# Dense blocks in halves between the weighings of the y stages, joint rows' old sums by one gather, late rows with the place innermost

**Profile.** One profiled execution on the slowest core, in us unless ns is written; L12 is line 12 of the kernel. 1 busy time (PEld: TensorE's weight loads), 2 busy tenths in 40 slices (PEclk: granted clock), 3 DMA queues, 4 the chain that ended last, 5 costly groups with the idle time before them and its releaser, 6 DMA issues.

```text
span 1297.9 us, 11796 instructions
## 1 busy us (share of the span) xinstructions
PE 567.6 (44%) x2487; PEld 408.2 (31%) x2487; DVE 797.3 (61%) x1788; ACT 315.9 (24%) x599; POOL 937.2 (72%) x993
## 2 busy tenths in 40 slices
PE   1585565555555565423322224222333567455500
PEld 1343333323333332122222213222222467444500
DVE  6765444444554468978898987799766554332320
ACT  0243222222232223022222211233222223111100
POOL 6777777777777776757777777367777477777775
PEclk9997766777777776766666667666666555555555
DMA  1401111111111112123232220222211100000000
GB/s 27 69 14 21 20 27 27 27 27 27 27 27 27 27 28 56 49 70 95 88 96 88 98 95 13 68 88 88 73 44 43 40 12 11 12 11 11 11 12 8
DMA packets 52634, 55.33 MB, mean 43 GB/s; under 512 B 25978, under 2 KB 49282, under 8 KB 52610
## 3 DMA queue, kind: packets, MB, share of 16 engines
q1 hardware_dynamic: 21058, 39.25, 8.7%
q0 software_dynamic: 31392, 15.74, 7.4%
q10 hardware_dynamic: 160, 0.10, 0.0%
HBM read 26.41 MB, written 29.00 MB: 43 GB/s over the span
## 4 chain that ended last, share of the span: by engine, by line
POOL 41%; DVE 23%; issue 23%; PE 9%; ACT 1%; DMA 1%; DVEq 1%; POOLq 0%; ACTq 0%; SPq 0%
POOL x_ring L551 23%; POOL out_dram L645 12%; POOL y_ring L551 6%; DVE bank L1427 4%; PE bank L867 2%; DVE bank L1462 2%; PE bank L901 2%; DVE sc_out L1359 2%; DVE st L1435 1%; DVE mk L1458 1%; DVE sc_in L1485 1%; DVE j_parts L1451 1%; DVE cz L1450 1%; PE bank L851 1%; DVE rd L1551 1%
## 5 line engine op out<-in xcount | busy, mean ns | idle before, releaser
L551 POOL DMA_INDIRECT y_ring<-y_by_slot,si_ring x364 | 343.5, 944 | 147.1 <-issue 110.1
L645 POOL DMA_INDIRECT out_dram<-o_ring,di_ring x196 | 192.6, 983 | 72.1 <-issue 59.8
L551 POOL DMA_INDIRECT x_ring<-in_x_dram,di_ring x196 | 185.8, 948 | 60.6 <-issue 60.6
L551 POOL DMA_INDIRECT x_ring<-in_x_dram,si_ring x196 | 185.8, 948 | 59.7 <-issue 59.1
L1346 DVE SCALAR_TENSOR_TENSOR hits<-bank,src,place 128x197 f32<-128x197 f32 x196 | 75.1, 421 | 208.5 <-PE bank L694 205.5
L851 PE MATMUL bank<-ident,x1d 128*128 128x128 f32 x196 | 44.5, 384 | 261.9 <-DVE x1d L1438 256.0
L851 PEld LDWEIGHTS bank<-ident,x1d 128*128 128x128 f32 x196 | 35.5, 203 | 266.1 <-issue 256.0
L901 PE MATMUL bank<-wf,ZT 128*128 128x32 f32 x392 | 87.9, 392 | 17.9 <-ACT ZT L1173 17.9
L901 PEld LDWEIGHTS bank<-wf,ZT 128*128 128x128 f32 x392 | 88.1, 332 | 23.4 <-ACT ZT L1173 23.4
L714 PE MATMUL bank<-ident,x_ring 128*128 128x128 f32 x98 | 26.3, 409 | 125.9 <-DMA x_ring<-in_x_dram,si_ring 120.0
L867 PEld LDWEIGHTS bank<-wd,x1T 128*128 128x128 f32 x392 | 73.8, 261 | 3.7
(11 more groups left out here) (294 smaller groups left out, 1405.2 us busy)
## 6 DMA issues: line engine op xcount, KB each, us to landing
xin<-in_x_dram SPq DMA_DIRECT2D x13, 960.0 KB
out_dram<-od SPq DMA_DIRECT2D x13, 960.0 KB
y_early<-T SPq DMA_DIRECT2D x26, 224.0 KB, 2.1
y_by_slot<-T SPq DMA_DIRECT2D x26, 224.0 KB, 2.5
y_ring<-y_by_slot,si_ring POOLq DMA_INDIRECT x364, 2.4
x_ring<-in_x_dram,di_ring POOLq DMA_INDIRECT x196
x_ring<-in_x_dram,si_ring POOLq DMA_INDIRECT x196
out_dram<-o_ring,di_ring POOLq DMA_INDIRECT x196, 2.1
```

The lines of the kernel that those rows point to most:

```text
L551: nc.gpsimd.indirect_dma_start(out=ring, out_offset=None, in_=table, in_offset=bass.IndirectOffsetOnAxis(ap=idx[:, s, k:k + 1], axis=0)).t ...
L645: nc.gpsimd.indirect_dma_start(out=out[:, :], out_offset=bass.IndirectOffsetOnAxis(ap=di_ring[:, s, k:k + 1], axis=0), in_=o_ring[:, s, k, ...
```

**Old kernel.**

| | us |
|---|---|
| median of 3 runs (lowest, highest) | 1298.06 (1296.11, 1301.56) |
| profiled execution, its own time | 1299.71 |
| span of its trace | 1297.9 |
| GpSimd (POOL) busy | 937.2 (72%) |
| VectorE (DVE) busy | 797.3 (61%) |
| TensorE (PE) busy | 567.6 (44%) |
| ScalarE (ACT) busy | 315.9 (24%) |

**Computes.**

```python
msg = concatenate([x[dst], x[src] - x[dst]])
m = relu(relu(relu(msg @ W1 + b1) @ W2 + b2) @ W3 + b3) @ W4 + b4
x1 = layernorm(x + segment_sum(m, dst) / maximum(count, 1))
dinv = where(deg > 0, rsqrt(deg), 0)          # deg = segment_sum(edge_weight, dst)
w_hat = -dinv[dst] * edge_weight * dinv[src]
Tx1 = segment_sum(w_hat * x1[src], dst)
Tx2 = 2 * segment_sum(w_hat * Tx1[src], dst) - x1
out = layernorm(x1 + relu(x1 @ Wc[0] + Tx1 @ Wc[1] + Tx2 @ Wc[2] + bc))
```

**Change tried.** Stage 1 no longer picks the joint rows' old sums in every chunk (`pick_sum`). GpSimd gathers them once, by an index `j_i`, from the stored y2, in the middle of the early gathers of stage 2; `joint_y2` adds the carried part. The final stage's `pick_joints` now also picks the sums of stage 1 from `S`. The late rows are laid out with the place innermost. In stage 1 the first half of dense block 0 moves ahead of the weighing of chunk 1. Before stage 2 the sum of dense block 6 (`B_BOTH`) moves ahead of the joint rows and the late rows, on TensorE too. The dense blocks of stage 2 are written out instead of looped, in halves: `dense_norms` and `dense_next`, one after each weighing, with the order of ScalarE to match. `both` and `weigh` are otherwise as they were.

```diff
-        late_rows = T1[:, T - C:TJ, :].rearrange("p t f -> p (t f)")
-        picked = mk[:, :, :].rearrange("p f t -> p (f t)")[:, 0:NL * D].rearrange("p (l f) -> p l f", f=D)
+        late_rows = T1[:, T - C:TJ, :].rearrange("p t f -> p f t")
+        picked = mk[:, :, :].rearrange("p f t -> p (f t)")[:, 0:NL * D].rearrange("p (f l) -> p f l", f=D)
...
+            def y_early(table, joints=None):
                 for k in range(C):
+                    if k == joints:
+                        pool.wait_ge(s_y2, 16 * (2 * LOOPS + 1))
+                        nc.gpsimd.indirect_dma_start(
+                            out=j_row[:, :], out_offset=None, in_=y2_dram[:, :],
+                            in_offset=bass.IndirectOffsetOnAxis(ap=j_i[:, 0:1], axis=0)).then_inc(s_jg, 16)
...
-            y_early(e2_dram)
+            y_early(e2_dram, joints=7)
...
             carry(2)
+            dense(B_BOTH, BANKS, P, B_BOTH * 4)
             pe.wait_ge(v_j2, 1)
...
             late(1)
-            with pe.Fori(B_BOTH, NK) as k:
+            with pe.Fori(B_BOTH + 1, NK) as k:
...
-                    pick_sum(at, sums, cols, C)
...
+            def joint_y2():
+
+                dve.wait_ge(s_jg, 16)
+                dve.tensor_tensor(j_y2, j_row[:, :], j_sq[:, :], ALU.add).then_inc(v_j2, 1)
...
             weigh_first(at, 1)
+            dense_squares_1(0)
+            dense_x1(at, 0)
             weigh(at, 1, 1, 0, 1)
-            dense_between(at, 0)
+            dense_sum(at, 0, 0)
+            dense_centre(at, 1)
...
+            dense_sum(at, B_BOTH, B_BOTH * 4)
+            joint_y2()
             dve.wait_ge(v_j2, 1)
             add_late(at, 2)
             weigh_first(at, 2)
-            weigh(at, 1, 1, 0, 2)
-            dense_sum(at, B_BOTH, B_BOTH * 4)
             dense_centre(at, B_BOTH + 1)
-            dense_squares_1(B_BOTH + 1)
-            dense_squares_2(B_BOTH)
-            dense_x1(at, B_BOTH + 1)
-            dense_out(at, B_BOTH)
-            dense_sum(at, B_BOTH + 1, (B_BOTH + 1) * 4)
-            dense_centre(at, B_BOTH + 2)
...
-            with dve.Fori(0, C_BOTH - 1) as i:
-                at = Steps(i * K_C + base)
-                both(at, i, i + (B_BOTH + 2), 2)
...
+            def dense_norms(k):
+                dense_squares_1(k)
+                dense_squares_2(k - 1)
+                dense_x1(at, k)
+                dense_out(at, k - 1)
+
+            def dense_next(k):
+                dense_sum(at, k, k * 4)
+                if k < NK - 1:
+                    dense_centre(at, k + 1)
+                else:
+                    dense_centre(at, k + 1, TAILP, TAILR)
+
+            for c in (1, 3, 5):
+                k = B_BOTH + (c + 1) // 2
+                weigh(at, c, 1, c // 2, 2)
+                dense_norms(k)
+                weigh(at, c + 1, 0, c // 2, 2)
+                dense_next(k)
+            k = B_BOTH + 4
+            dense_norms(k)
+            weigh(at, 7, 1, 3, 2)
+            dense_next(k)
+            weigh(at, 8, 0, 3, 2)
+            dense_norms(k + 1)
+            weigh(at, 9, 1, 4, 2)
+            dense_next(k + 1)
+            dense_norms(k + 2)
+            weigh(at, 10, 0, 4, 2)
+            dense_next(k + 2)
+            weigh(at, 11, 1, 5, 2)
...
-                at.link(dve.tensor_tensor(cz[:, :, :], T1[:, cols, :], over_f(joint_ps[:, cols], C), ALU.mult))
...
+                two_picked = (cz[:, :, :], sqf[:, C:C2, :])
+                at.done(dve.tensor_tensor(two_picked[0], S[:, cols, :], over_f(joint_ps[:, cols], C), ALU.mult))
+                at.link(dve.tensor_tensor(two_picked[1], T1[:, cols, :], over_f(joint_ps[:, cols], C), ALU.mult))
+                for k in range(2):
+                    ins = dve.tensor_reduce(j_parts[:, k, :], two_picked[k].rearrange("p t f -> p f t"), AX, ALU.add)
```

More of the change, by code:

```diff
@@ L178, in build @@
         j_sq = sb("j_sq", [P, D])
-        j_s2 = sb("j_s2", [P, D])
+        j_row = sb("j_row", [P, D])
+        j_i = sb("j_i", [P, 1], I32)
         tailT = sb("tailT", [D, P])
@@ L241, in build @@
         nd2_ps = bank[5][:, T:2 * T]
-        late_ps = [bank[i][:, 0:NL * D] for i in range(4)]
+        late_ps = [bank[i][:, 0:NL * D].rearrange("p (f l) -> p f l", f=D) for i in range(4)]
         added_ps = bank[6][:, 0:C * D].rearrange("p (t f) -> p t f", f=D)
@@ L268, in build @@
         s_ge = sem("s_ge")
+        s_jg = sem("s_jg")
         s_e1 = sem("s_e1")
@@ L470, in _ @@
             sp.dma_start(e2_st[:, T - C:TJ, :], none).then_inc(s_zero, 16)
+            sp.dma_start(y2_st[:, T, :], zeros[:, 0:D]).then_inc(s_zero, 16)
             with sp.Fori(0, LAST) as c:
@@ L515, in _ @@
                 sp.dma_start(y2_st[:, t0:t1, :], T1[:, t0:t1, :]).then_inc(s_y2, 16)
+            sp.wait_ge(s_zero, 16 * 7)
             sp.wait_ge(v_j2, 1)
@@ L580, in _ @@
             x_chunk(LAST, 1, end=True)
-            def y_early(table):
+            def y_early(table, joints=None):
                 for k in range(C):
+                    if k == joints:
[3 more added lines that the diff above has]
+                            in_offset=bass.IndirectOffsetOnAxis(ap=j_i[:, 0:1], axis=0)).then_inc(s_jg, 16)
                     nc.gpsimd.indirect_dma_start(
@@ L604, in _ @@
             pool.wait_ge(v_slot, 1)
-            pool.wait_ge(s_zero, 16 * 6)
+            pool.wait_ge(s_zero, 16 * 7)
             pool.wait_ge(s_e1, 16 * LAST)
@@ L873, in _ @@
             carry(2)
+            dense(B_BOTH, BANKS, P, B_BOTH * 4)
             pe.wait_ge(v_j2, 1)
-            need(pe, a_dT, B_BOTH * 4)
-            need(pe, v_dh, B_BOTH * 4)
+            need(pe, a_dT, (B_BOTH + 1) * 4)
+            need(pe, v_dh, (B_BOTH + 1) * 4)
             late(1)
-            with pe.Fori(B_BOTH, NK) as k:
+            with pe.Fori(B_BOTH + 1, NK) as k:
                 dense(k, BANKS, P, k * 4)
@@ L1123, in _ @@
                 spread_mask(c, 1)
+                if c == 1:
+                    deviate_1(0)
+                    move_x1T(0)
                 keep_sums(c, 1)
-            deviate_1(0)
-            move_x1T(0)
             with act.Fori(0, B_BOTH - 1) as i:
@@ L1138, in _, with squares, deviations @@
             nc.scalar.copy(S[:, T - C + LAST2:T, :], out_2[:, :, 1:3].rearrange("p f t -> p t f")).then_inc(a_S_end, 1)
+            move_x1T(B_BOTH * 4)
             act.wait_ge(s_y2, 16 * (2 * LOOPS + 2))
             act.wait_ge(s_e2, 16 * LAST)
-            for c in range(2):
-                spread_mask(c, 2)
-                keep_sums(c, 2)
[L1145 to L1152, removed]
+            def squares(k):
+                square_2(k - 1)
+                square_1(k)
+            def deviations(k):
+                deviate_1(k)
+                deviate_2(k - 1)
+            spread_mask(0, 2)
+            keep_sums(0, 2)
+            spread_mask(1, 2)
+            for c in (1, 3, 5):
+                k = B_BOTH + (c + 1) // 2
+                squares(k)
+                keep_sums(c, 2)
+                spread_mask(c + 1, 2)
+                deviations(k)
+                move_x1T(k * 4)
+                keep_sums(c + 1, 2)
+                spread_mask(c + 2, 2)
+            k = B_BOTH + 4
+            squares(k)
+            deviations(k)
+            move_x1T(k * 4)
+            keep_sums(7, 2)
+            spread_mask(8, 2)
+            squares(k + 1)
+            keep_sums(8, 2)
+            spread_mask(9, 2)
+            deviations(k + 1)
+            move_x1T((k + 1) * 4)
+            keep_sums(9, 2)
+            spread_mask(10, 2)
+            squares(k + 2)
+            deviations(k + 2)
+            move_x1T((k + 2) * 4)
+            keep_sums(10, 2)
+            spread_mask(11, 2)
+            keep_sums(11, 2)
             square_2(NK - 1)
@@ L1424, in _ @@
             link(dve.tensor_tensor(j_scat[:, :], tmp[:, 4:5], tmp[:, 2:3], ALU.add))
+            link(dve.tensor_scalar(tmp[:, 3:4], tmp[:, 0:1], float(TJ), -1.0, ALU.mult, ALU.add))
+            link(dve.tensor_tensor(tmp[:, 3:4], tmp[:, 3:4], tmp[:, 1:2], ALU.add))
+            link(dve.tensor_tensor(tmp[:, 3:4], tmp[:, 3:4], zero_at[:, :], ALU.subtract))
+            link(dve.tensor_scalar(tmp[:, 2:3], tmp[:, 1:2], 0.0, None, ALU.is_gt))
+            link(dve.tensor_tensor(tmp[:, 3:4], tmp[:, 3:4], tmp[:, 2:3], ALU.mult))
+            link(dve.tensor_tensor(j_i[:, :], tmp[:, 3:4], zero_at[:, :], ALU.add))
             def norm_sum(at, rows, of, n, pn=P):
@@ L1446, in spread @@
                 return a.rearrange("p (o t) -> p o t", o=1).broadcast_to([P, D, n])
[L1448 to L1452, removed]
             def add_late(at, stage):
@@ L1457, in add_late @@
                     dve.wait_ge(t_late, (stage - 1) * C + k + 1)
-                    dve.tensor_tensor(picked, late_ps[k % 4].rearrange("p (l f) -> p l f", f=D),
-                                      late_at[:, k, :].rearrange("p (l o) -> p l o", o=1).broadcast_to([P, NL, D]),
```

(52 more changed lines are left out.)

**Effect.** The edit saved 2.3% of the run time.

The changed kernel took 1267.93 us (median of 4 runs, 1267.32 to 1270.19) against 1298.67 us for the kernel before (4 runs): 30.7 us less, a ratio of 0.977 with a 95% interval of 0.974 to 0.979. The profiled execution's span went from 1297.9 to 1266.0 us.

A forecast was written before the change was run, and what follows sets the result against it. GpSimd was taken to set the pace, with row gathers every 1.25 us and scatters at 1.29 us. Gains of 3 (stage 1), 21.7 (stage 2) and 4 (ahead of scatters) gave about 28 us, so 1270 us, range 1258 to 1286.

The forecast's parts named there:

- two waits of GpSimd for VectorE: GpSimd standing for VectorE's weighings: 21.7 us in stage 2, about 7 us in stage 1; both expected to go.
- The stage 2 wait: Stage 2 gathers, begun at 773.4 us, stand 21.7 us until VectorE weighs chunk 2; expected to go whole.
- The start of the y2 gathers: Stage 2's first gathers put at 770 us instead of 773.4, behind a new chain of store, joint gather and store.
- stage 1's wait: About 7 us of GpSimd waiting in stage 1, expected to go, with only 3 us coming through to stage 2.
- The way to a slower kernel: Joint gather, block 6 and store queue badly, y2 gathers start 35 us later: 1305 us; slower by over 0.5%: 0.04.
- The wait ahead of the scatters: GpSimd's wait between the stage 2 gathers and the scatters: was 12 us, should be 8.
- The premise that failed: Dropped old sums (about 2 us a chunk, stage 1) and a late-row reduction a third shorter give slack GpSimd cannot use.
- the part put at nothing: VectorE's lighter work, from old sums dropped and a shorter late-row reduction: no term in the forecast sum.
- The final stage: Picking both joint sums there costs 1.5 us a chunk, hidden behind scatters of 18 us.

**Why the prediction was right.**

**The main cause.** The prediction said that GpSimd's row gathers and scatters set the end, that two waits of GpSimd for VectorE would go, and that this is nearly the whole gain. The measured 30.7 us are that: the wait in stage 2 for the weighing of chunk 2 fell from 21.66 to 0.30 us, the one in stage 1 from 7.36 to 0.31 us, and the one ahead of the first scatter from 11.37 to 5.59 us, while GpSimd's busy time stayed at 938 us. VectorE had run a block and a half of dense work between two weighings, which left 47.3 us between the emptying of chunk 1 and that of chunk 2 in stage 2, and the ring of two chunks covers only 35 us of gathers:

```profile
798.14 0.93 DVE L1485 TENSOR_TENSOR sc_in<-y_ring,bank 128x448 f32<-128x448 f32 x1
...
845.45 0.93 DVE L1485 TENSOR_TENSOR sc_in<-y_ring,bank 128x448 f32<-128x448 f32 x1
```

With half a block between them these two weighings start 11.7 us apart (797.9 and 809.6), and the buffer comes free in time. The new order of the dense work alone, put into the kernel before, brought it to 1273.9 us, 22.8 us less than the 1296.7 us measured beside it; everything else without that order brought 8.2 us (1288.4).

**The stage 2 wait.** The prediction had it go whole, 21.7 us, and 21.4 went. It put the stretch of 45 us down to late rows and dense work; the trace has dense work alone there (47.3 us), while the late rows come ahead of chunk 1's weighing, so that VectorE empties chunk 1 at 799.1 us, 8.2 us after its fourteen gathers (773.4 to 790.9). Within the order it is the cutting of the dense blocks in halves that counts. With whole blocks put back between pairs of weighings the kernel took 1282.1 us, with waits of 7.3 us ahead of chunk 4 and 11.3 us ahead of the scatters. With the halves kept and only block 6's sum put behind chunk 1 it took 1266.5 us, the same as the changed kernel: with the halves, moving block 6 ahead of the late rows is not needed. With whole blocks that move does count: the wait ahead of chunk 4 is 7.3 us with it and 15.0 without it and without the new order of stage 1.

**The start of the y2 gathers.** Of the 7 us of stage 1's wait the prediction let 3 come through to the first gather of stage 2 (the y2 gathers), since the last y2 store, the joint gather and the joint rows' store now stand in a chain behind block 6. 4.9 us came through. The chain is there: GpSimd stands 2.48 us for that store, because VectorE adds the joint rows only at 766.0 us, after block 6; with block 6 put back behind chunk 1 the addition was at 758.5 us and the wait 0.83 us, the usual one behind the index copies. The way to a slower kernel, a start 35 us later by this chain, was far off. The Trainium skill, "DMA: Bandwidth & Descriptors", section "Anatomy of one DMA — SWDGE (gpsimd) path", gives about 2.0 us per transfer that do not depend on its size, most of it waiting for the target's receipt. The trace is near that for one small transfer of this chain: the joint gather, 16 KB, landed after 2.4 us; how much of it is the receipt no run here shows.

**The wait ahead of the scatters.** Predicted to fall from 12 to 8 us, it fell from 11.4 to 5.6. This is the term that was mis-sized, by 2 us: with the new order alone the wait was 8.1 us, the size predicted, and the further 2.5 us came with VectorE's lighter work. Once the last full block's sum is done before chunk 11 is weighed, the way from that weighing's scan to the first scatter is 34.9 us (967.8 to 1002.8) instead of 43.8 (990.9 to 1034.6). Of these 8.9 us some 3 are lost again, as chunk 11's scan now comes 29.4 us ahead of the end of the gathers and not 32.4.

**The premise that failed.** The prediction held that dropping the old sums and shortening the late rows' reduction gives VectorE slack that GpSimd cannot use further. It can. With the order alone, the sums still picked in stage 1 and the late rows as before, the kernel took 1273.9 us, 6 us more than with both (8 us by the gains). VectorE came to the last chunk of stage 1 at 755.8 us instead of 748.0, weighed chunk 1 of stage 2 8 us late, and GpSimd waited 4.8 us ahead of chunk 3 and 2.5 us longer for the first scatter. As the order saves 22.8 us alone, the rest 8.2 alone and both 30.7, the two parts hardly overlap in sum, though in stage 1 either one takes most of the wait away. The forecast of 28 us is thus right in part by luck: the two big waits were to go by the order, which by itself falls 5 us short of it, and the part put at nothing made up the rest. No run separates the old sums from the late rows' layout. The traces say that the layout gave little: the reduction fell by a third, as predicted, but TensorE's product, for which the prediction had no term, became dearer, and a step of the late rows went from 1.70 only to 1.61 us, 1.3 us in fourteen. The old sums cost 2 us in each of thirteen chunks, and somewhat less in the last.

**The final stage.** Picking both joint sums there was said to hide behind the scatters. It does: from the first scatter to that of the joint rows both kernels need 253.65 us.

**What to carry to other kernels.**

Where one engine feeds a ring and another empties it between long pieces of side work, compare the longest stretch between two emptyings with what the ring holds, less the lag with which the first of the two comes behind its gathers, and not the averages: here 47 us of stretch and 8 us of lag against 35 us, with VectorE 61% busy overall. By this estimate 20.5 us are missing, and the gathers stood 21.7. The lag counts as much as the stretch: with stretches of 32.6 and 32.4 us the waits were 7.3 us where the lag was 8.6 (whole blocks, block 6 ahead of the late rows) and 1.3 us where it was 2.8 (halves, block 6 behind chunk 1). Cut the side work so that each piece between two emptyings fits, and put what must end early ahead of the last ones. Work taken off an engine that shows slack still counts if its lag at the end of one stage delays the opening of the next.

**What the runs showed of the hardware.**

The late rows' product reads its moving operand with 128 bytes between neighbouring elements after the change. At a granted clock of 1.00 (2.4 GHz, 524 to 536 us in both kernels) the record of a matmul instruction of 480 fp32 columns lasts 983 ns instead of 566. Each product is two such records, which overlap: the pair took 1.07 us before, and after it fourteen pairs ran 22.9 us without a break, 1.64 us each. So TensorE became what the step waits for. In the slice of 12 us TensorE was busy for 8.57 us before and for all of it after (slice, then busy us of PE, weight loads, DVE, ACT, granted clock, DMA share, GB/s; for the banks' instructions alone):

```profile
524.00:536.00 12.00, 8.57 (x18) 2.55 (x16) 11.52 (x15) 0.00 (x0) 1.00 0.09 14
```

```profile
524.00:536.00 12.00, 12.00 (x16) 3.08 (x15) 9.76 (x15) 0.00 (x0) 1.00 0.08 13
```

VectorE's reduction of the same 480 elements fell from 971 to 661 ns when its inner elements became neighbours, so the layout moved the cost more than it cut it. The Trainium skill, "SBUF — State Buffer", section "Door 1: The DMA port swizzle", says that consecutive accesses to the same 16-byte line get full bandwidth and that each access that crosses to a new line pays a penalty. The trace agrees for both engines, by these two pairs of times.
